# A macaron block on one core: another order of the steps, and another order of the transfers at the start

## The diff under test

Three parts. The scheduler's `rest` gets an offset per kind of step and group or sequence (306 numbers in us, `AHEAD`, where before all offsets were 0); the estimated durations of some steps are changed; and on the SyncE queue, of the transfers at the start, only the 15 zeroed blocks of slots that group 0 uses stay ahead of the last four loads of `w13`. The other zeros and `x` of sequences 1 to 3 go behind `w2` and the late constants. Every step itself, its tile sizes and its buffers stay as they are.

```diff
-ZERO_DMAS = 2 * -(-MOST_B // (2 * TILES))
+ZERO_FIRST = -(-blocks(0) // (2 * TILES))
+ZERO_REST = -(-MOST_B // (2 * TILES)) - (-(MOST_B - blocks(0)) // (2 * TILES))
-AHEAD = (0,) * (2 * NG + B + 1)
+LATE_COST, SWAP_COST = 3, 4
+AHEAD = {
+    ('x_in', 1): 133, ('x_in', 2): 22, ('x_in', 3): 117, ('late_in',): 171, ('zero_in',): -379, ('zero_rest',): -14,
...
+    ('up_a', 4): -144, ('up_b', 4): 74, ('act', 4): -46,
...
+    ('C', 3): -345, ('read', 3): -865, ('y_add', 3): 9, ('gate_y', 3): 339, ('out_proj', 3): 16, ('out_add', 3): 255,
+}
...
-        op("in", 0.0, ("x_in", b), lag=3.0 + 8 * (b > 0))
+        op("in", 0.0, ("x_in", b), lag=4.5 + (25.0 + b) * (b > 0))
...
-    op("in", 0.0, ("w2_in",), lag=36.0)
+    op("in", 0.0, ("zero_rest",), lag=33.0)
+    op("in", 0.0, ("w2_in",), lag=26.0)
...
-        op("ACT", 0.3 * nt, ("norm", "ffn", n), ...
+        op("ACT", 0.48 * nt, ("norm", "ffn", n), ...
...
-                op("PE", 0.72, ("up_a", q), ...
+                op("PE", 0.75, ("up_a", q), ...
...
-                op("ACT", 0.6, ("decay", b, s, i), ...
+                op("ACT", 0.71, ("decay", b, s, i), ...
...
-    for s in ops:
-        rest[s] += AHEAD[of[s]]
+    rest = {s: level[s] + ahead.get(kin(s), 0) for s in ops}
...
+            def zero(i, k0, k1, done):
+
+                n = 2 * TILES
+                for k in range(k0, k1, n):
+                    end = min(k + n, k1)
+                    flat = x_slots[i][128 * k:128 * end, :].rearrange("(p k) h -> p (k h)", p=128)
+                    sp.dma_start(flat, zeros[:, 0:(end - k) * H]).then_inc(done, 16)
+
             def load_w(e):
...
                 if e == STAGING - 1:
                     sp.wait_ge(zeros_set, 1)
-                    n = 2 * TILES * H
-                    for i in range(2):
-                        flat = x_slots[i].rearrange("(p k) h -> p (k h)", p=128)
-                        for at in range(0, MOST_B * H, n):
-                            end = min(at + n, MOST_B * H)
-                            sp.dma_start(flat[:, at:end], zeros[:, 0:end - at]).then_inc(zeros_out, 16)
-                    for b in range(1, B):
-                        sp.dma_start(res[:, b * TILES:(b + 1) * TILES, :], xv[:, b * TILES:(b + 1) * TILES, :]).then_inc(x_in[b], 16)
+                    zero(0, 0, blocks(0), zeros_first)
                 if e == E - 1:
...
+                    for b in range(1, B):
+                        sp.dma_start(res[:, b * TILES:(b + 1) * TILES, :], xv[:, b * TILES:(b + 1) * TILES, :]).then_inc(x_in[b], 16)
+                    zero(1, 0, MOST_B, zeros_rest)
+                    zero(0, blocks(0), MOST_B, zeros_rest)
...
             def scatter(n, k):
...
-                    if n < 2:
-                        pool.wait_ge(zeros_out, 16 * ZERO_DMAS)
+                    if n == 0:
+                        pool.wait_ge(zeros_first, 16 * ZERO_FIRST)
+                    elif n <= 2:
+                        pool.wait_ge(zeros_rest, 16 * ZERO_REST)
...
             def gather(n, k):
...
+                if n == 0 and k == 0:
+                    pool.wait_ge(zeros_rest, 16 * ZERO_REST)
```

More of the change, by code:

```diff
@@ L80 @@
 LOOK = 0.3
-AHEAD = (0,) * (2 * NG + B + 1)
-def plan():
-    ops, of, home = {}, {}, [2 * NG + B]
+LATE_COST, SWAP_COST = 3, 4
+AHEAD = {
+    ('x_in', 1): 133, ('x_in', 2): 22, ('x_in', 3): 117, ('late_in',): 171, ('zero_in',): -379, ('zero_rest',): -14,
+    ('w2_in',): -45, ('split_hi',): 201, ('a_exp',): 216, ('a_neg',): 434, ('conv_w',): 22, ('stats', 'ffn', 0): 7,
+    ('rstd', 'ffn', 0): -150, ('nmr', 'ffn', 0): 191, ('norm', 'ffn', 0): 74, ('turn', 0): 127, ('xT', 0): 19,
+    ('gate', 0): 722, ('score', 0): 115, ('choose', 0): 159, ('rank', 0): -60, ('place', 0): 118, ('regs', 0): -66,
+    ('weigh', 0): 115, ('gate_exp', 0): -6, ('load_x', 0): 42, ('turn_x', 0): -167, ('x_hi', 0): -85, ('x_lo', 0): 13,
+    ('up_a', 0): -635, ('up_b', 0): 341, ('act', 0): 561, ('h', 0): 52, ('hT', 0): 36, ('down', 0): 403,
+    ('evac', 0): -60, ('store', 0): 434, ('gather', 0): 15, ('combine', 0): 264, ('stats', 'ffn', 1): -249,
+    ('rstd', 'ffn', 1): 251, ('nmr', 'ffn', 1): 859, ('norm', 'ffn', 1): -182, ('turn', 1): 12, ('xT', 1): 2,
+    ('gate', 1): 462, ('score', 1): -25, ('choose', 1): -214, ('rank', 1): -239, ('place', 1): 125, ('regs', 1): -14,
+    ('scatter', 1): 15, ('weigh', 1): -55, ('gate_exp', 1): -17, ('load_x', 1): -78, ('turn_x', 1): 15,
+    ('x_hi', 1): 42, ('up_b', 1): -464, ('act', 1): -269, ('h', 1): 1142, ('turn_h', 1): -798, ('hT', 1): -105,
+    ('down', 1): -281, ('evac', 1): -8, ('store', 1): 53, ('gather', 1): -167, ('combine', 1): 84,
+    ('stats', 'ffn', 2): 9, ('rstd', 'ffn', 2): 35, ('nmr', 'ffn', 2): 14, ('norm', 'ffn', 2): 144, ('turn', 2): -238,
+    ('xT', 2): -20, ('gate', 2): -1577, ('score', 2): 90, ('choose', 2): -26, ('place', 2): 8, ('regs', 2): -26,
+    ('scatter', 2): -271, ('weigh', 2): -3, ('gate_exp', 2): 507, ('load_x', 2): -305, ('turn_x', 2): -11,
+    ('x_hi', 2): -512, ('up_a', 2): 142, ('up_b', 2): -126, ('act', 2): -237, ('h', 2): -74, ('turn_h', 2): -739,
+    ('hT', 2): -13, ('down', 2): -108, ('evac', 2): -14, ('store', 2): 36, ('gather', 2): -396, ('combine', 2): -5,
+    ('stats', 'ffn', 3): 79, ('rstd', 'ffn', 3): -72, ('norm', 'ffn', 3): 17, ('turn', 3): 229, ('xT', 3): -136,
+    ('score', 3): -59, ('choose', 3): 5, ('place', 3): -13, ('regs', 3): 96, ('scatter', 3): -31, ('weigh', 3): -301,
+    ('gate_exp', 3): -363, ('load_x', 3): 219, ('turn_x', 3): -57, ('x_hi', 3): -29, ('x_lo', 3): -1,
+    ('up_a', 3): -277, ('up_b', 3): -1898, ('act', 3): -43, ('h', 3): -176, ('turn_h', 3): -288, ('hT', 3): 532,
+    ('down', 3): -62, ('evac', 3): -167, ('store', 3): 77, ('gather', 3): -283, ('combine', 3): -286, ('out', 0): 123,
+    ('out', 1): 39, ('stats', 'ffn', 4): 107, ('rstd', 'ffn', 4): -40, ('nmr', 'ffn', 4): 1782,
+    ('norm', 'ffn', 4): 252, ('turn', 4): -1035, ('xT', 4): 357, ('gate', 4): 2, ('score', 4): 129,
+    ('choose', 4): -137, ('place', 4): 14, ('regs', 4): -39, ('scatter', 4): 26, ('weigh', 4): -887,
+    ('gate_exp', 4): 275, ('load_x', 4): 346, ('x_lo', 4): -34, ('up_a', 4): -144, ('up_b', 4): 74, ('act', 4): -46,
+    ('h', 4): -73, ('turn_h', 4): -65, ('hT', 4): -3, ('down', 4): -4, ('evac', 4): -118, ('store', 4): 125,
+    ('combine', 4): -52, ('stats', 'ffn', 5): 110, ('rstd', 'ffn', 5): -123, ('nmr', 'ffn', 5): 19,
+    ('norm', 'ffn', 5): 198, ('turn', 5): 119, ('xT', 5): 44, ('gate', 5): 9, ('choose', 5): 2, ('rank', 5): -316,
+    ('place', 5): 252, ('regs', 5): -158, ('scatter', 5): 173, ('weigh', 5): 1, ('gate_exp', 5): -12,
+    ('load_x', 5): -78, ('x_hi', 5): -76, ('x_lo', 5): 21, ('up_a', 5): 271, ('act', 5): 412, ('h', 5): -804,
+    ('hT', 5): 151, ('down', 5): 28, ('evac', 5): 61, ('store', 5): -190, ('gather', 5): -286, ('combine', 5): -22,
+    ('out', 3): 152, ('stats', 'mid', 0): 508, ('rstd', 'mid', 0): -40, ('norm', 'mid', 0): -61, ('turn_mid', 0): 7,
+    ('xm', 0): -471, ('conv', 0): -230, ('u', 0): -31, ('x_dbl', 0): 35, ('dt_low', 0): 8, ('bc_hi', 0): 111,
+    ('bc', 0): 175, ('dt_proj', 0): 103, ('dt_z', 0): -144, ('sp_exp', 0): -3, ('sp_one', 0): -43,
+    ('sp_mask', 0): -404, ('sp_rest', 0): 67, ('sp_dt', 0): -31, ('dtu', 0): 52, ('y_begin', 0): 90,
+    ('in_proj', 0): 26, ('z', 0): 307, ('B', 0): 554, ('drive', 0): -21, ('decay', 0): 1225, ('scan', 0): -788,
+    ('C', 0): 232, ('read', 0): -90, ('y_add', 0): 59, ('gate_y', 0): 59, ('out_add', 0): -30,
+    ('stats', 'mid', 1): 27, ('rstd', 'mid', 1): -55, ('nmr', 'mid', 1): -101, ('norm', 'mid', 1): 15,
+    ('turn_mid', 1): 217, ('xm', 1): 213, ('conv', 1): 117, ('x_dbl', 1): 27, ('bc_hi', 1): 57, ('bc_lo', 1): 6,
+    ('dt_proj', 1): 106, ('dt_z', 1): 2, ('sp_exp', 1): 88, ('sp_ln', 1): -84, ('sp_one', 1): 48, ('sp_mask', 1): 12,
+    ('sp_rest', 1): -146, ('sp_dt', 1): -67, ('dtu', 1): -159, ('y_begin', 1): -356, ('in_proj', 1): -7,
+    ('z', 1): 125, ('B', 1): -8, ('drive', 1): -621, ('decay', 1): -1187, ('scan', 1): 12, ('C', 1): 376,
+    ('read', 1): -1667, ('y_add', 1): 202, ('gate_y', 1): -383, ('out_proj', 1): -551, ('out_add', 1): -819,
+    ('stats', 'mid', 2): 38, ('nmr', 'mid', 2): -4, ('norm', 'mid', 2): 441, ('turn_mid', 2): 29, ('xm', 2): 153,
+    ('conv', 2): -24, ('u', 2): 278, ('x_dbl', 2): 8, ('dt_low', 2): 150, ('bc_hi', 2): -13, ('bc_lo', 2): 11,
+    ('bc', 2): 68, ('dt_proj', 2): 86, ('dt_z', 2): 116, ('sp_ln', 2): -53, ('sp_one', 2): 4, ('sp_mask', 2): -28,
+    ('sp_rest', 2): -417, ('sp_dt', 2): 11, ('dtu', 2): -172, ('y_begin', 2): -142, ('in_proj', 2): -112,
+    ('z', 2): -245, ('B', 2): -290, ('drive', 2): -993, ('decay', 2): -537, ('scan', 2): -23, ('C', 2): 148,
+    ('read', 2): -1983, ('y_add', 2): 129, ('gate_y', 2): -59, ('out_proj', 2): 6, ('out_add', 2): -1663,
+    ('stats', 'mid', 3): -374, ('rstd', 'mid', 3): -49, ('nmr', 'mid', 3): -239, ('turn_mid', 3): 1, ('xm', 3): -179,
```

(80 more changed lines are left out.)

## The program it belongs to

```python
def _L0_ffn_ref(hidden_states, gate_w, w1, w2, w3):        # E = 8 experts, F = 512, top 2
    x = hidden_states.reshape(-1, Hv)
    scores = x @ gate_w.T
    mult1, mult2, idx = _sparse_mixer_top2(scores, JITTER_EPS)
    for e in range(E):
        w_tok = mult1 * (idx[:, 0] == e) + mult2 * (idx[:, 1] == e)
        h = jax.nn.silu(x @ w1[e].T) * (x @ w3[e].T)
        out = out + w_tok[:, None] * (h @ w2[e].T)

def _mamba_fwd(...):                                       # DI = 256 channels, DS = 16 states
    u = silu(causal depthwise conv of 4 over in_proj(x))
    dt = softplus(...); Bm, Cm = ...                       # from x_proj(u)
    def step(h, inp):                                      # a scan over the 512 tokens of a sequence
        h = h * jnp.exp(dt_t[..., None] * A) + (dt_t * u_t)[..., None] * B_t[:, None, :]
        y = jnp.einsum('bds,bs->bd', h, C_t)
    return out_proj((ys + u * D) * silu(z))

x = L0_attn_x                                              # (4, 512, 128)
x = x + 0.5 * ffn(layernorm(x))
x = x + mamba(layernorm(x))
x = x + 0.5 * ffn(layernorm(x))
```

## Baseline

| what | value |
|---|---|
| median of 3 runs | 799.54 us (799.38 to 799.58) |
| the profiled execution | 798.88 us, span of its profile 796.7 us |
| busy in the span: TensorE, VectorE, ScalarE, GpSimd | 494.6, 563.8, 440.3, 321.3 us |
| mean granted TensorE clock | 0.809 of full speed |

### Profiler output for the unedited kernel

The page is one execution under the profiler, slowest core; times in us unless marked ns, Lnnn a source line. Parts: engine busy times, 40 slices in busy tenths (PEclk is TensorE's granted clock), DMA queues, the critical chain, the costliest instruction groups (busy, mean ns, idle before and its releaser), DMA issues. The chain is left out here.

```text
span 796.7 us, 8988 instructions
## 1 busy us (share of the span) xinstructions
PE 494.6 (62%) x2468; PEld 351.5 (44%) x2468; DVE 563.8 (71%) x854; ACT 440.3 (55%) x635; POOL 321.3 (40%) x226
## 2 busy tenths in 40 slices
PE   1099459977659868421644742228777871789990
PEld 1078347754435556100212310017454751668980
DVE  5623325359998989999987999998977796533421
ACT  3354255687858978622348563137897860445540
POOL 1500430717452332657433359733333238530303
PEclk9999869987979999655855755559987985799996
DMA  9810120121100000001000000100000001421201
GB/s 318 317 37 14 50 66 24 60 61 47 30 4 21 14 14 14 26 10 27 1 0 1 0 17 24 53 13 1 27 14 24 14 28 36 105 65 54 73 28 49
DMA packets 41021, 35.50 MB, mean 45 GB/s; under 512 B 3976, under 2 KB 35984, under 8 KB 40976
## 3 DMA queue, kind: packets, MB, share of 16 engines
q1 hardware_dynamic: 36880, 26.54, 10.4%
q0 software_dynamic: 4096, 8.40, 3.8%
HBM read 19.72 MB, written 15.20 MB: 44 GB/s over the span
## 5 line engine op out<-in xcount | busy, mean ns | idle before, releaser
L631 POOL TENSOR_TENSOR y<-y,prod 128x1024 f32<-128x1024 f32 x64 | 153.5, 2398 | 209.8 <-DVE prod L1197 182.7
L1188 DVE TENSOR_TENSOR_SCAN state<-ring 128x512 f32<-128x512 f32 x128 | 186.0, 1486 | 4.9 <-ACT ring L780 2.7
L1124 DVE TENSOR_TENSOR h<-act,ps_b 128x512 f32<-128x512 f32 x106 | 72.6, 684 | 107.3 <-PE ps_b L846 76.9
L880 PE MATMUL ps_d<-w_sb,hT 128*128 x848 | 120.9, 287 | 18.6 <-ACT hT L700 17.5
L880 PEld LDWEIGHTS ps_d<-w_sb,hT 128*128 128x128 f32 x848 | 111.4, 198 | 38.2 <-issue 33.3
L780 ACT ACTIVATE ring<-dt,a_neg 128x512 f32<-128x512 f32 x128 | 86.2, 714 | 64.0 <-DVE state L1188 63.6
L603 POOL DMA_INDIRECT x_slots<-normed,slot x64 | 69.0, 1078 | 122.8 <-DVE slot L1083 105.9
L694 ACT ACTIVATE act<-ps_a 128x512 f32<-128x512 f32 x106 | 63.3, 597 | 69.6 <-DVE h L1124 40.2
L615 POOL DMA_INDIRECT y_got<-y_slots,slot x64 | 67.2, 1050 | 83.0 <-DMA y_slots<-y_sorted 62.5
L700 ACT ACTIVATE hT<-ps_t 128x512 f32<-128x512 f32 x106 | 63.0, 595 | 43.7 <-PE ps_t L868 43.5
L1197 DVE TENSOR_TENSOR prod<-state,ps_C 128x1024 f32<-128x1024 f32 x64 | 78.0, 1218 | 7.0 <-PE ps_C L932 3.0
(11 more groups left out here) (127 smaller groups left out, 831.2 us busy)
## 6 DMA issues: line engine op xcount, KB each, us to landing
x_sorted<-x_slots SPq DMA_DIRECT2D x22, 256.0 KB, 2.8
y_slots<-y_sorted SPq DMA_DIRECT2D x22, 256.0 KB, 2.2
ring<-w SPq DMA_DIRECT2D x8, 512.0 KB, 7.7
x_slots<-y_got SPq DMA_DIRECT2D x4, 512.0 KB, 9.3
w_sb<-w SPq DMA_DIRECT2D x8, 256.0 KB, 8.1
x_sorted<-x_slots SPq DMA_DIRECT2D x6, 192.0 KB, 2.5
y_slots<-y_sorted SPq DMA_DIRECT2D x6, 192.0 KB, 2.0
res<-x SPq DMA_DIRECT2D x4, 256.0 KB, 11.1
```

Of the source, the lines that this page charges most:

```text
L631: nc.gpsimd.tensor_tensor(y[:, :, :], y[:, :, :], prod[:, n % 2], ALU.add).then_inc(y_added, 1)
L880: last = nc.tensor.matmul(tile(ps_d, j), hT[:, f * 128:(f + 1) * 128], w2_sb[:, bass.ds(e, 1), f, :], start=(f == 0), stop=(f == FC - 1))
L1124: TT(h[:, q % 2, :], act[:, :], ps_b[q % 2][:, :], ALU.mult).then_inc(h_done, 1)
L1188: nc.vector.tensor_tensor_scan(state_sb[:, i, :], decay[:, n % RING_A, i * L:(i + 1) * L], drive[:, i, :], 0.0, ALU.mult, ALU.add).then_in ...
```

## A guess before measuring

VectorE was taken to bound the kernel from 165 to 668 us, the FFN's path after that. The sum was 799.5 - 20 - 8 - 5 - 1, about 765 us, 8 times in 10 between 742 and 788.

## Measured

New time over old: 1.0249, so slower.

The changed kernel took 821.25 us (median of 4 runs, 816.42 to 824.11), the kernel before 799.56 us beside it. The ratio is 1.0249, 95% interval [1.0181, 1.0316]: slower by 2.5%, where about 4% faster was forecast. The profiled run took 816.42 us, with a span of 814.3 us against 796.7 and a granted TensorE clock of 0.814 of full speed against 0.809.

The account below looks back on a forecast made before the run.

Parts of the forecast that it names:

- The work itself stays; only idle time can go.: From 165 to 668 us: VectorE's 451 busy us counted as fixed, so only its 52 idle us could shrink.
- The middle: Mamba stretch, 165 to 668 us: denser packing may give 8 of VectorE's 52 idle us.
- The tail: After 668 us: moving 15 FFN blocks earlier takes up to 42 us off; two thirds of the net gain, 20 us.
- The head: Start of the kernel, up to about 42 us: earlier w13 is off the path, so only 1 us gained.
- the stretch from there to the first state: From 42 to 165 us, where TensorE idles 23 us: denser packing gives 5 us.
- The way to the other side: Whole kernel: order fits estimates, not chip; engines wait at their heads, group 4 delays scans; about 808 us, chance 0.09.

## Review

### Why the prediction was wrong

The main cause of the measured outcome: the new order puts `drive` (VectorE's product that the next state's scans read) ahead of `read` (VectorE's product of this state that GpSimd's `y_add` adds up). So `read` releases `y_add` and VectorE's next scan at the same time, GpSimd starts first, and the scans stand still until `y_add` is done. The 128 scans, on the engine that bounds the Mamba layer, went from 186.0 to 245.9 us, and the kernel from 799.56 to 821.25. With one wait added to the changed kernel, so that `y_add` starts behind the next state's scans, the scans took 161.3 us and the kernel 737.25 us. With the transfers put back as before and the new order kept, it still took 817.12 us.

- **"The work itself stays; only idle time can go."** This is the step that failed. The forecast took the 451 us that VectorE is busy in the Mamba stretch as fixed work and looked for gains and losses in its 52 idle us alone. Some of that busy time was waiting: a scan held up by GpSimd shows as a longer instruction and not as idle time. The mean scan of 1.486 us was in the rows beside the scheduler's 1.21, and the forecast used the first as a duration, without asking what the difference was. With the wait added to the kernel before, the mean is 1.30 us. The difference depends on which steps stand side by side, and that is just what the change alters.
- **The middle, counted as 8 us less of VectorE's idle time.** From the first `read` to the last `gate_y` it is 535.3 us in place of 486.8, 48.5 more. The idle time did fall, by 10.5 us (46.1 to 35.6), about as forecast; the busy time, which the sum left out, grew by 59.0 us, and the scans alone by 59.9. The three parts of the span add up: -5.7 up to the first `read`, +48.5, and -25.2 behind the last `gate_y` give 17.6 us, the difference of the spans (814.3 and 796.7).
- **The tail, counted as 20 us less.** That was two thirds of the net gain from 15 blocks of the FFN moved ahead of the last `gate_y`. The size is near, 25.2 us less (104.1 in place of 129.3), but in part by luck. Only 4 blocks moved (26 are left there in place of 30); at 2.83 us a block, the forecast's own price, they are 11.3 us. The forecast had nothing for the other change there: the last group's first scatter follows the last `gate_y` after 20.1 us in place of 32.5, 12.4 us sooner. No run separates the two. The tail is 104 us with the added wait as well, so the collision has no part in it.
- **The head, counted as 1 us less from the earlier weights, and the stretch from there to the first state, counted as 5 less.** Together right, by luck: the first `read` starts at 174.9 us in place of 180.6. The head was wrong in sign: the first block starts at 45.7 us in place of 41.8, and its last wait is for a `w_lo`, a step on the weights that VectorE does late in the new order, with either placing of the transfers. From there to the first `read` it is 129.2 us in place of 138.8, 9.6 less and not 5. The forecast also took the moved transfers to be off the path. In the old order they were not: alone they cost 5.8 us (805.71 against 799.87). In that run's trace VectorE waits 13.3 us for the `x` now sent last, ahead of work that the first block needs, and the first sorted load lands some 3 us later too.
- **The way to the other side, 808 us, with a chance of 0.09.** It named that the order fits the scheduler's estimates and not the chip, and even the scan's two numbers, but had engines waiting at their heads for late steps and group 4 in the scans' way as the mechanism. The runs don't bear that out: VectorE's idle time in the middle fell, and with the wait added to both kernels the changed one is 54 us faster (737.25 against 791.43 us). The chance was too small for a schedule that rests on who comes first by hundredths of a microsecond.

What stays open: with `drive` put back behind `read` the changed kernel took 795.11 us and the scans 202.4 us, 43.5 less, but VectorE idled 16.3 us more between the first `read` and the last `gate_y`; no run isolates why. With the wait added to the kernel before, 24 us of shorter scans gave 8.4 us: other steps of VectorE grew by 6.1 us in their place, and between the first `read` and the last `gate_y` its idle time by 10.7; why it idled isn't shown either.

### What to carry to other kernels

Before you take an engine's busy time as work, compare the mean of its instructions with their median or with what the schedule assumes: the scans' median was 1.215 us before and 1.218 after, the means 1.486 and 1.959. Where two engines exclude each other, who goes first must be made sure of by a wait and not by an estimate: a planned order is only kept across engines where a semaphore enforces it. Here one wait in 56 of 64 states was worth 84 us. A gain of 68 us in the plan came out as a loss of 22 us without it, and as a gain of 63 us with it (737.25 against 799.87).

### What the runs showed of the hardware that was not expected

- The exclusion is as good as complete, and whichever starts first goes on. Two scans that started 0.05 us behind a `y_add` of 2.34 us took 4.49 us; alone they take 2.34. The other way round, in the kernel before, a `y_add` that started inside the first scan of a pair took 3.16 us in place of 2.35, and the second scan then waited for it:

```profile
379.44 4.44 DVE L1188 TENSOR_TENSOR_SCAN state<-ring 128x512 f32<-128x512 f32 x2
...
379.63 3.16 POOL L631 TENSOR_TENSOR y<-y,prod 128x1024 f32<-128x1024 f32 x1
```

- A small step waits as long as a large one. In the changed kernel with the wait added, `nmr`, 128x4 elements, started at 390.33 us, 0.07 us behind a `y_add`, and took 2.31 us; its other nine executions took 0.15 to 0.20 us. Large steps that read one of their inputs from PSUM, `drive` and `read`, stayed at 1.21 us beside `y_add`.
- Behind a `read` that ended at 387.34 us, GpSimd's `y_add` began after 0.09 us and VectorE's own next scan, which also waits for a semaphore of that `read`, after 0.14 us. So it is in all 39 such places of the changed kernel. The engine that waits for its own result wasn't the first to see it in any of them.
